# Attention block: the output bias moved between TensorE and VectorE by step, with new orders of work

### What does this kernel compute?

```python
def conv1x1_relu(x, w, b):
    return relu(einsum('oc,bchw->bohw', w, x) + b)

n = group_norm(x)                      # 32 groups of 4 channels, per sample
q, k, v = (conv1x1_relu(n, w, b) for w, b in ((wq, bq), (wk, bk), (wv, bv)))
# for every sample and every column w: attention over the 256 rows h
attn = softmax(einsum('bwhc,bwgc->bwhg', q, k) / sqrt(128))
o = einsum('bwhg,bwgc->bwhc', attn, v)
x = x + conv1x1_relu(o, wfc, bfc)
```

### What was edited?

The bias bfc is added by TensorE only in steps where VectorE has two pieces of statistics; in all others the bias matmul is left out, and VectorE adds the bias with the relu in PSUM and then adds the result to x. TensorE's order of products becomes v, k, q, fv; ScalarE normalises before the second high half of the probabilities; VectorE takes the first piece of statistics ahead of the maxima and the output pass behind them. Loading and measuring of the next sample begin earlier (steps 4 and 6 of a sample in place of 6 and 9), with one or two pieces a step. The statistics' end is cut into four parts. Parameters are loaded by ScalarE's queue, and the weights prepared by ScalarE and GpSimd. TensorE's program is now a loop by samples with inner loops, as on the other engines.

```diff
-STORE, LOAD, MEASURE = 3, 6, 9
+STORE, LOAD, MEASURE = 3, 4, 6
+MEASURED = [1] + [2] * 13 + [1] * 5
+FULL = [MEASURE + n for n, pieces in enumerate(MEASURED) if pieces == 2]
+BEHIND = 3
...
# SyncE: the parameters' DMAs leave its queue (ScalarE's queue issues them, bfc also as a column)
...
# TensorE
-            def step(i, par):
+            def step(i, par, biased):
...
                     wait(pe, x_lo_done, i + 2)
+                    wait(pe, v32_done, i + 1)
+                    product(v_hw, qkv_passes(2, nxt)).then_inc(v_in_psum, 1)
+                    wait(pe, k32_done, i + 1)
+                    product(k_hw, qkv_passes(1, nxt)).then_inc(k_in_psum, 1)
                     wait(pe, q32_done, i + 1)
                     product(q_hw, qkv_passes(0, nxt)).then_inc(q_in_psum, 1)
-                    wait(pe, k32_done, i + 1)
-                    product(k_hw, qkv_passes(1, nxt)).then_inc(k_in_psum, 1)
...
-                if live(i + 1):
-                    wait(pe, v32_done, i + 1)
-                    product(v_hw, qkv_passes(2, nxt)).then_inc(v_in_psum, 1)
...
-                                       [(bias16[:, :], ones[:, :])] +
+                                       ([(bias16[:, :], ones[:, :])] if biased else []) +
...
-            steps(pe, step, -1, N + 1)
+                    stretches = [(2, FULL[0] - 1, False), (FULL[0] - 1, FULL[-1], True), (FULL[-1], PAIRS, False)]
# (each stretch a loop of two steps; the last sample is one stretch without the bias matmul)
...
# ScalarE
-                if live(i - 1):
-                    high_half(i - 1, nxt, 1)
                 if live(i + 2):
...
+                if live(i - 1):
+                    high_half(i - 1, nxt, 1)
+                if live(i + 2):
                     wait(act, xn_done, i + 3)
-                    wait(act, v_in_psum, i + 1)
+                    wait(act, q_in_psum, i + 1)
...
+            act.wait_ge(wT_in_psum, 1)
+            nc.scalar.activation(wT[:, :, :].rearrange("p n c -> p (n c)"), q_ps[:, :], ACT.Copy).then_inc(wT_done, 1)
+            act.wait_ge(wT_done, 1)
+            nc.scalar.activation(wT_hi[:, :, :], wT[:, 0:3, :], ACT.Copy).then_inc(wT_done, 1)
# GpSimd
-                if isinstance(p, int) and p == 28 and not (isinstance(s, int) and s == B - 1):
+                if isinstance(p, int) and p == 29 and not (isinstance(s, int) and s == B - 1):
                     normaliser(s + 1, 1 - buf)
+            pool.wait_ge(wT_done, 2)
+            nc.gpsimd.tensor_tensor(wT_lo[:, :, :], wT[:, 0:3, :], wT_hi[:, :, :], ALU.subtract).then_inc(wT_done, 1)
# VectorE
-            statistics = (aggregate, group_means, group_variance)
+            statistics = (aggregate, group_means, squares, group_variance)
...
             def step(i, par, buf, p, s, measured=(), loads=None, statistic=None):
                 nxt = 1 - par
-                if live(i - 3):
...
-                    wait(dve, u_in_psum, i - 2)
-                    nc.vector.scalar_tensor_tensor(place, u_hw, 0.0, place, ALU.max, ALU.add).then_inc(y_done, 1)
+                statistics_of(measured[:1], buf, loads)
                 if live(i):
...
-                statistics_of(measured[:1], buf, loads)
+                if live(i - BEHIND):
...
+                    wait(dve, u_in_psum, i - 2)
+                    if isinstance(p, int) and p in FULL and loads is not None:
+                        nc.vector.scalar_tensor_tensor(place, u_hw, 0.0, place, ALU.max, ALU.add).then_inc(y_done, 1)
+                    else:
+                        nc.vector.tensor_scalar(u_ps[:, :], u_ps[:, :], b_raw[:, 3:4], 0.0,
+                                                ALU.add, ALU.max).then_inc(relu_done, 1)
+                        wait(dve, relu_done, relus(i, p, s, loads))
+                        nc.vector.tensor_tensor(place, place, u_hw, ALU.add).then_inc(y_done, 1)
                 if live(i):
                     reciprocal_sum(i, 0)
...
-            dve.wait_ge(wT_in_psum, 1)
-...              # wT, wT_hi, wT_lo on VectorE
```

More of the change, by code:

```diff
@@ L89, in build @@
         wT_hi, wT_lo = sb("wT_hi", [C, 3, C], F16), sb("wT_lo", [C, 3, C], F16)
-        b_raw = sb("b_raw", [C, 3])
+        b_raw = sb("b_raw", [C, 4])
         bq_scaled = sb("bq_scaled", [C, 1])
@@ L136, in build @@
         turn = sem("turn")
-        u_in_psum, y_done = sem("u_in_psum"), sem("y_done")
+        u_in_psum, relu_done, y_done = sem("u_in_psum"), sem("relu_done"), sem("y_done")
         pieces_done = sem("pieces_done")
@@ L154, in wait @@
                 eng.wait_ge(semaphore, value)
[L156 to L165, removed]
         def samples(eng, step, sample, last):
@@ L185, in _ @@
                              x_dram[0, :, c * CHUNK:(c + 1) * CHUNK]).then_inc(loaded[0][c], 16)
[L186 to L193, removed]
             for c in range(CHUNKS):
@@ L306, in _ @@
             pe.wait_ge(ident_done, 2)
-            pe.wait_ge(params_in, 7 * 16)
+            pe.wait_ge(params_in, 8 * 16)
             for n in range(4):
@@ L312, in _, with sample @@
             pe.wait_ge(bias_done, 6)
-            steps(pe, step, -1, N + 1)
+            def sample(s, buf, loads):
+                base = s * PAIRS
+                for p in range(2):
+                    step(base + p, p % 2, False)
+                if loads is None:
+                    stretches = [(2, PAIRS - 4, False)]
+                else:
+                    stretches = [(2, FULL[0] - 1, False), (FULL[0] - 1, FULL[-1], True), (FULL[-1], PAIRS, False)]
+                for lo, hi, biased in stretches:
+                    if lo % 2:
+                        step(base + lo, 1, biased)
+                        lo += 1
+                    with pe.Fori(lo, hi - hi % 2, 2) as p:
+                        step(base + p, 0, biased)
+                        step(base + p + 1, 1, biased)
+                    if hi % 2:
+                        step(base + hi - 1, 0, biased)
+                for p in range(stretches[-1][1], PAIRS):
+                    step(base + p, p % 2, False)
+            samples(pe, lambda i, par, buf, p, s: step(i, par, False), sample, N + 1)
         @block.scalar
@@ L369, in sample @@
                     step(base + p, p % 2, buf, p, s)
-            act.wait_ge(params_in, 7 * 16)
+            for n, w_dram in enumerate((wq, wk, wv, wfc)):
+                act.dma_start(w_raw[:, n, :], w_dram).then_inc(params_in, 16)
+            for n, b_dram in enumerate((bq, bk, bv, bfc)):
+                act.dma_start(b_raw[:, n:n + 1], b_dram.rearrange("(c a) -> c a", a=1)).then_inc(params_in, 16)
+            act.wait_ge(row_zero, 1)
+            for row in (0, 32):
+                act.dma_start(b_row[row:row + 1, :], bfc.rearrange("(a c) -> a c", a=1)).then_inc(row_in, 16)
+            act.wait_ge(params_in, 8 * 16)
             nc.scalar.activation(bq_scaled[:, :], b_raw[:, 0:1], ACT.Copy, scale=SCALE).then_inc(bq_done, 1)
             act.wait_ge(bq_done, 1)
+            act.wait_ge(wT_in_psum, 1)
+            nc.scalar.activation(wT[:, :, :].rearrange("p n c -> p (n c)"), q_ps[:, :], ACT.Copy).then_inc(wT_done, 1)
+            act.wait_ge(wT_done, 1)
+            nc.scalar.activation(wT_hi[:, :, :], wT[:, 0:3, :], ACT.Copy).then_inc(wT_done, 1)
             samples(act, step, sample, N)
@@ L460, in group_means, with squares @@
                 spread(s, 2, stat[:, :], group[:, :])
+            def squares(s, buf):
                 nc.vector.tensor_scalar(neg_mean[buf][:, :], group[:, 0:1], -1.0, None, ALU.mult)
-                chained(s, 6, nc.vector.tensor_tensor(stat[:, 2:3], stat[:, 0:1], group[:, 0:1], ALU.subtract))
-                chained(s, 7, nc.vector.tensor_tensor(stat[:, 3:4], stat[:, 2:3], stat[:, 2:3], ALU.mult))
+                chained(s, 6, nc.vector.tensor_scalar(stat[:, 2:3], stat[:, 0:1], group[:, 0:1], None, ALU.subtract))
+                chained(s, 7, nc.vector.tensor_scalar(stat[:, 3:4], stat[:, 2:3], stat[:, 2:3], None, ALU.mult))
             def group_variance(s, buf):
@@ L475, in reciprocal_sum, with relus @@
                 nc.vector.reciprocal(rsum[w][:, :], sums[w][:, :]).then_inc(rsum_done[w], 1)
+            def relus(i, p, s, loads):
+                full = sum(f <= p for f in FULL) if loads is not None else 0
+                if not isinstance(s, int):
+                    return s * (PAIRS - len(FULL)) + p + 1 - BEHIND - full
+                return i + 1 - BEHIND - min(s, B - 1) * len(FULL) - full
             def step(i, par, buf, p, s, measured=(), loads=None, statistic=None):
                 nxt = 1 - par
-                if live(i - 3):
-                    behind = isinstance(p, int) and p < 3
-                    col = (p - 3 + PAIRS if behind else p - 3) * PAIR
-                    place = Xhw[1 - buf if behind else buf][:, :, bass.ds(col, PAIR)]
-                    wait(dve, u_in_psum, i - 2)
```

(23 more changed lines are left out.)

### Where does the old version spend its time?

One profiled execution on the slowest core, in us unless ns is written; L12 is line 12 of the kernel. 1 busy time (PEld: TensorE's weight loads), 2 busy tenths in 40 slices (PEclk: granted clock), 3 DMA queues, 4 the chain that ended last, 5 costly groups with the idle time before them and its releaser, 6 DMA issues.

```text
span 3226.6 us, 75888 instructions
## 1 busy us (share of the span) xinstructions
PE 3134.6 (97%) x19972; PEld 2389.1 (74%) x19972; DVE 2619.3 (81%) x4843; ACT 2797.2 (87%) x7170; POOL 2789.7 (86%) x2598
## 2 busy tenths in 40 slices
PE   5999999999999999999999999999999999999996
PEld 3777777777777777777777777777777777777775
DVE  6887878788797887978878788787888879888774
ACT  5888889898998989888889898888988888888985
POOL 5888888888988889888888888888888898888985
PEclk9999999999999999999999999999999999999998
DMA  7448759496694967949578495875948769496555
GB/s 251 87 83 211 172 129 245 87 225 153 152 229 88 240 134 170 212 96 249 116 185 199 102 257 102 202 177 123 249 91 221 157 143 238 83 237 140 135 145 163
DMA packets 1156247, 538.65 MB, mean 167 GB/s; under 512 B 1090034, under 2 KB 1090548, under 8 KB 1156084
## 3 DMA queue, kind: packets, MB, share of 16 engines
q1 hardware_dynamic: 1156084, 537.30, 71.6%
HBM read 134.48 MB, written 134.22 MB: 83 GB/s over the span
## 4 chain that ended last, share of the span: by engine, by line
PE 85%; DVE 4%; issue 4%; ACT 3%; POOL 3%; DMA 0%; SPq 0%; ACTq 0%; POOLq 0%; DVEq 0%
PE s_ps L269 25%; PE u_ps L253 21%; PE fv_ps L285 13%; PE q_ps L253 9%; PE v_ps L253 9%; PE k_ps L253 9%; ACT probs_w L345 2%; POOL probs_w L406 1%; POOL p L389 1%; DVE pieces L433 1%; ACT q L351 1%; DVE stat L463 1%; ACT xn L334 0%; DVE spreadT L447 0%; DVE negmax_w L488 0%
## 5 line engine op out<-in xcount | busy, mean ns | idle before, releaser
L389 POOL TENSOR_TENSOR p<-probs_w,p 128x512 f16<-128x512 f32 x1024 | 1167.1, 1161 | 128.9 <-ACT p L321 128.1
L406 POOL TENSOR_TENSOR probs_w<-probs_w,rsum_w 128x512 f32<-128x512 f32 x1024 | 1044.0, 1040 | 216.1 <-DVE rsum_w L475 215.0
L345 ACT ACTIVATE probs_w<-s_ps,negmax_w 128x256 f32<-128x256 f32 x2048 | 941.0, 471 | 298.4 <-POOL p L389 208.7
L269 PE MATMUL s_ps<-k,q 128*128 128x256 f32 x4096 | 973.9, 381 | 30.1 <-ACT q L351 30.1
L269 PEld LDWEIGHTS s_ps<-k,q 128*128 128x128 f32 x4096 | 738.1, 190 | 127.5 <-ACT q L351 41.2
L253 PE MATMUL u_ps<-pT,fv_hi 128*128 128x256 f16 x4096 | 811.6, 273 | 0.0
L488 DVE TENSOR_REDUCE negmax_w<-s_ps 128x2 f32<-128x512 f32 x1024 | 698.5, 689 | 127.7 <-PE s_ps L269 73.9
L321 ACT ACTIVATE p<-probs_w 128x512 f16<-128x512 f32 x1024 | 641.2, 645 | 49.9 <-POOL probs_w L406 25.1
L401 POOL TENSOR_TENSOR x_lo<-xn,x_hi 128x512 f16<-128x512 f32 x512 | 592.2, 1157 | 6.7 <-ACT x_hi L338 6.7
L285 PEld LDWEIGHTS fv_ps<-wT,v 128*128 128x128 f32 x4096 | 537.7, 191 | 74.4 <-issue 1.0
L253 PE MATMUL u_ps<-pT,fv_lo 128*128 128x256 f16 x2048 | 558.8, 273 | 0.0
(11 more groups left out here) (57 smaller groups left out, 3364.5 us busy)
## 6 DMA issues: line engine op xcount, KB each, us to landing
x_sample<-in_x SPq DMA_DIRECT2D x256, 512.0 KB, 4.9
out_x<-x_sample SPq DMA_DIRECT2D x256, 512.0 KB, 3.3
pT<-p SPq DMA_TRANSPOSE x1024, 3.2
w_raw<-in_L_conv_wq SPq DMA_DIRECT2D x1, 64.0 KB, 3.2
w_raw<-in_L_conv_wk SPq DMA_DIRECT2D x1, 64.0 KB, 3.0
w_raw<-in_L_conv_wv SPq DMA_DIRECT2D x1, 64.0 KB, 2.8
w_raw<-in_L_conv_wfc SPq DMA_DIRECT2D x1, 64.0 KB, 2.5
b_row<-in_L_conv_bfc SPq DMA_DIRECT2D x2, 0.5 KB
```

The source lines that it names most:

```text
L269: last = nc.tensor.matmul(s_ps[w][:, a * H:(a + 1) * H], q32[:, w, a * 128:(a + 1) * 128], k32[:, w, :], start=True, stop=True)
L345: last = nc.scalar.activation(probs[par][w][:, a, :], s_ps[w][:, a * H:(a + 1) * H], ACT.Exp, bias=negmax[w][:, a:a + 1], accum_out=sums[w ...
L389: nc.gpsimd.tensor_tensor(p16[par][:, 1, w, :, :], probs[par][w][:, :, :], p16[par][:, 0, w, :, :], ALU.subtract).then_inc(p_lo_done, 1)
L406: nc.gpsimd.tensor_tensor(probs[par][w][:, :, :], probs[par][w][:, :, :], rsum[w][:, :].rearrange("p (a o) -> p a o", o=1).to_broadcast([1 ...
```

### How long did it take before?

| | before |
|---|---|
| time, median of 3 runs | 3229.24 us (3228.86 to 3229.36) |
| time of the profiled execution | 3228.51 us |
| its span | 3226.6 us |
| TensorE matmuls busy | 3134.6 us (97%) |
| VectorE busy | 2619.3 us (81%) |
| ScalarE busy | 2797.2 us (87%) |
| GpSimd busy | 2789.7 us (86%) |
| chain that ended last, TensorE's share | 85% |
| mean granted clock of TensorE | 0.996 |

### Did it help?

The edit saved 2.8% of the run time.

The changed kernel takes 3137.74 us (median of 6 runs, 3136.68 to 3138.98) against 3229.24 us: the ratio is 0.9718, 95% interval 0.9708 to 0.9729, or 91.5 us less.

A forecast was written before the change was run, and what follows sets the result against it. TensorE was taken as the limit, busy 90.00 of 90 and 70.96 of 72 us. From 3229 us, less 70 for bias matmuls, plus 15 given back, less 1 at the start: 3173 us, range 3152 to 3222.

The forecast's parts named there:

- The cut of the statistics' end, put at nothing: End of the statistics on VectorE: the prediction's sum has no term for cutting it.
- The row that the forecast read: Busy times in two stretches: TensorE 90.00 of 90 and 70.96 of 72 us, VectorE 81.24 and 51.30.
- TensorE sets the pace, so its matmuls count in full: TensorE: two bias matmuls removed in each of 317 steps, 0.22 us a step, save 70 us.
- Should give back some 15 us: Steps with one piece, just level at about 5.9 us, and reciprocal and k queueing behind VectorE's longer pass: 15 us lost.
- VectorE has room: VectorE in 317 steps: about 0.75 us more each, 238 us; 2619 becomes about 2857 us of a 3160 us span.
- The way that the forecast named for the slower side: ScalarE and GpSimd hang on VectorE's reciprocals; half the added 0.75 us reaching TensorE's next scores makes 3278 us; slower 0.15.
- The start, 1 us less: Kernel start: gains about 1 us, as VectorE no longer prepares weights.

### Why was the prediction wrong, and what was right?

The change takes the bias matmul from TensorE in 317 of 512 steps, gives VectorE a bias-and-relu pass there, and changes orders, statistics and the start. It measured 91.5 us less, 3137.7 us; the forecast was 3173 us, and the range began at 3152. Two causes make the result: the move of the bias is worth 60.0 us (3197.8 us with the bias on TensorE in all steps and everything else changed), and the end of the statistics in four parts is worth 33.6 us (3195.7 us when put alone into the kernel before; with it go two operations in another form and GpSimd's normaliser a step later, and these shares weren't taken apart). The new queue of the parameters costs 2.1 us (3135.7 us with the old queue). The three add up: -33.6 - 60.0 + 2.1 = -91.5. The 60.0 us come only with VectorE's new order, the maxima ahead of the output pass: with its old order the kernel took 3213.2 us, more than the 3197.8 us with the bias left on TensorE.

- **The cut of the statistics' end, put at nothing: this step failed, and it is the one that put the time out of the range.** The sum had matmuls, 15 us given back and the start, and no term for waits of the kernel before, as if TensorE at 97% had nothing to win in them. The weight loads of its scores stood 41.2 us for q, and four steps in each of 15 samples lost 2.4 us, 36 us in all, behind a part of the statistics that held VectorE 3.5 us. The row that the forecast read had a sign of it: TensorE was busy 70.96 of 72 us, and the missing 1.0 us are two waits for q in the waits view of that stretch. With the 33.6 us that the four parts are worth, the sum would be 3139 us; without the 15 us alone it would be 3158, still in the range.
- **TensorE sets the pace, so its matmuls count in full: nearly right.** It is busy 75 of 75 and 45 of 45 us in two stretches after. The sum had 70 us for the bias; 60.0 came, as about 8 are lost again at six repeats of the outer loop, where VectorE stands up to 2.6 us and the first step of a sample takes 7.1 to 7.4 us in place of 5.87.
- **"Should give back some 15 us" by queueing behind the longer pass: near in size, wrong in place.** About 10 us came back, most of them at those repeats. The steps with one piece or none, where the forecast had put them, run at 5.87 us, TensorE's own time. That the size is near is luck.
- **VectorE has room: right in number, but its busy time doesn't show it.** The new pass took 237.7 us (238 forecast). The forecast took the room from busy shares and named no order of VectorE for it. With VectorE's old order alone put back, and the same work, the kernel took 75.4 us more, and the scores' weight loads waited 74.5 us for q, most of it in the five steps of each sample in which the statistics end. The way that the forecast named for the slower side, VectorE's work delaying TensorE's next scores, is thus real (it went over the maxima and q, where the forecast had the reciprocals), and VectorE's new order closes it. The new orders of TensorE and ScalarE did nothing that can be told beside VectorE's old one: with all three old ones it took 3214.3 us. VectorE's busy time became 2733 us and not 2857, mostly because records overlap more where it works back to back (265 us in place of 177).
- **The start, 1 us less: wrong in sign.** The first product came 7.55 us later, as the rows of bfc took 9.75 us to land from ScalarE's queue beside the chunks of x. VectorE's relief from the weights came to nothing, since it waits for those rows. By the medians it costs 2.1 us.

Why the statistics' small operations were so long: tensor_tensor on one column took 0.15 and 0.16 us with GpSimd idle, and 0.74 and 1.08 us in the running kernel, ending within 0.03 us of GpSimd's operations in all 15 samples. The Trainium skill, "SBUF — State Buffer", section "SBUF: two separate sides", says that a VectorE operation with two SBUF inputs and a GpSimd operation that reads SBUF exclude each other for a whole instruction, whichever starts first. The trace agrees for these two: they ended as GpSimd's operations ended. As tensor_scalar, with a column as its scalar, the same arithmetic took 0.21 us beside a busy GpSimd. The spread's tensor_scalar, with one SBUF input, took 0.80 us in the same part, ended with a GpSimd operation too, and took 0.18 us in the next part; no run here takes that apart.

### What carries over to other kernels?

Before work is moved from the engine that sets the pace, read its waits as well as its busy time: 97% busy left 36 us in one place of each sample, worth more than half as much as the matmuls removed. Work that nobody waits for soon (here the output pass) belongs behind the pass that feeds the other engines (here the maxima): with the same 1.5 us in front of them the kernel took 75 us more, 58 of them in the five steps of a sample where a small serial chain, the end of the statistics, came on top. Such chains are best cut so that no part delays a step by more than its slack; room that an engine has on average does not tell whether it has it there.

### What was not expected of the hardware?

An operation of VectorE on 128 x 1 elements with two SBUF inputs took up to 1.08 us beside GpSimd, against 0.16 us with GpSimd idle. Small transfers on a second queue landed late while the first was full: wq, 64 KB, took 4.4 us to land and the bk column 9.3 us, against 3.2 and 2.2 us in the kernel before, behind one chunk on the same queue as x. A gain of 7.15 us at the start reached the end with only 2.1 us by the medians.
